# A four-layer graph network on one core: the attention layer's values and first steps move into the layer before it

## What was changed

- `stage_aggregate`, which served layers 1 and 2, becomes `stage_second` and `stage_softmax`, both unrolled instead of looped.
- In `stage_second` the score of the next layer is a 257th column of the projection (weights times `a2`), where GpSimd multiplied and VectorE summed before; its last two blocks' values are made by VectorE, and the maximum and the powers of two come at its end.
- In `stage_softmax` every pair of blocks (4 tiles) gets its attention values as soon as it is projected: each node has a power of four of its own, relative to nothing but a floor that the first two tiles' maximum sets. The first eight tiles' row scores are stored, the score rows and the masks are loaded, and ScalarE makes the steps of the first four groups. The last pair is finished in `stage_attend`.
- In `stage_attend` the power is shifted by the true maximum only in the mask's pattern; one row factor `bq` multiplies only the second sum (two factors `ab` multiplied both before). Statistics are spread over three heads, ScalarE normalizes, a block later and with scale and offset; GpSimd makes four steps of a head instead of three, from head 1 instead of head 3. In the last head ScalarE takes the low sums out, and half of the last block's normalization.

```diff
-def stage_aggregate(net, kind, x_old, x_new, w_next, a3):
+def stage_second(net, x_old, x_new, w_next):
...
-                    c.step(dve.tensor_reduce(f[:], v32[:, :, 0:D], AX.X, ALU.add))
-                    c.join()
-                    c.step(dve.tensor_scalar(tiles(net.k2, row), f[:], LOG2E, ROUND, ALU.mult, ALU.add))
+                c.step(dve.tensor_scalar(k2, score_sums, LOG2E, ROUND, ALU.mult, ALU.add))
...
+def pair_scores(net, dve, c, q):
...
+    c.step(dve.tensor_scalar(kk, s, LOG2E / 2.0, ROUND, ALU.mult, ALU.add))
+    c.join()
+    c.step(dve.scalar_tensor_tensor(kk, kk, ROUND, net.floor16[:], ALU.subtract, ALU.max))
+    c.join()
+    c.step(dve.scalar_tensor_tensor(net.rd[:, 0], kk, -LN4_HI, s, ALU.mult, ALU.add))
+    c.join()
+    c.step(dve.scalar_tensor_tensor(net.rd[:, 0], kk, -LN4_LO, net.rd[:, 0], ALU.mult, ALU.add))
+    c.step(dve.scalar_tensor_tensor(net.rd[:, 1], s, SLOPE, net.top16[:], ALU.mult, ALU.subtract))
+    c.step(dve.tensor_scalar(pair_tiles(net.s_less, q), s, -1.0, None, ALU.mult))
+def pair_exps(net, act, q):
...
+    act.activation(net.e[:], net.rd[:], ACT.Exp, bias=net.lift[:]).then_inc(net.exps, 1)
+def pair_products(net, pool, q):
+    pool.wait_ge(net.exps, q + 1)
+    at_least(pool, net.low_done, 2 * q)
+    for pn in range(2):
+        pool.tensor_tensor(net.v2[:, pn], net.WhB[:].rearrange("p t h f -> p (t h) f"),
+                           net.e[:, pn].rearrange("p (n o) -> p n o", o=1).broadcast_to([P, 2 * TB * H, FH]), ALU.mult)\
+            .then_inc(net.v2_ready, 1)
+def pair_hi(net, act, q, pn):
+    act.wait_ge(net.v2_ready, 2 * q + pn + 1)
+    act.activation(pair_values(net, q, pn, 0), net.v2[:, pn], ACT.Copy, scale=1.0 / LOW).then_inc(net.hi_done, 1)
+def pair_lo(net, dve, q, pn):
+    dve.wait_ge(net.hi_done, 2 * q + pn + 1)
+    dve.wait_ge(net.v2_ready, 2 * q + pn + 1)
+    dve.scalar_tensor_tensor(pair_values(net, q, pn, 1), pair_values(net, q, pn, 0), -LOW, net.v2[:, pn],
+                             ALU.mult, ALU.add).then_inc(net.low_done, 1)
+def make_steps(net, act, g, j, h):
...
+def stage_softmax(net, x_old, x_new, w_next, a3, s_rows):
...
+                    if b >= 4 and b % 2 == 0 and k in (1, 3):
+                        pair_hi(net, act, b // 2 - 2, k // 2)
...
+                    if k == 5 and b >= 3 and b % 2:
...
+                        pair_exps(net, act, b // 2 - 1)
...
+                    if b >= STEPS_AT and k in STEP_K:
+                        g, j = b - STEPS_AT, STEP_K.index(k)
...
+                        last = make_steps(net, act, g, j, 0)
...
+                    if k == 4 and b >= 3 and b % 2:
+                        dve.wait_ge(scored, b - 1)
+                        q = b // 2 - 1
+                        pair_scores(net, dve, Steps(dve, net.parts_ready, q * PAIR_STEPS), q)
+                    if k in (4, 6) and b >= 4 and b % 2 == 0:
+                        pair_lo(net, dve, b // 2 - 2, k // 2 - 2)
...
 def stage_attend(net, x_old, out, s_rows):
...
-    OWN = (1, 4, 7)
+    OWN = (1, 3, 5, 7)
...
-            return n >= H - 1 and j == QJ - 1 and k in OWN
+            return n >= 1 and j == QJ - 1 and k in OWN
...
+                    if h == 0 and b >= 2 and 2 <= k < 6:
+                        norm(b - 2, range(2 * k - 4, 2 * k - 2))
...
-                dve.tensor_tensor(u[:], u[:], net.ab[:, b * IT:(b + 1) * IT, h]
-                                  .rearrange("p t (s o) -> p t s o", o=1).broadcast_to([P, IT, 2, FH]), ALU.mult)\
-                    .then_inc(joined, 1)
+                dve.tensor_tensor(u[:, :, 1], u[:, :, 1], net.bq[:, b * IT:(b + 1) * IT, h:h + 1]
+                                  .broadcast_to([P, IT, FH]), ALU.mult).then_inc(joined, 1)
...
-                    if n < H - 1:
-                        if k in (2, 5):
-                            values(first_unit[n + 1] + k // 5)
-                        if k in (4, 7):
-                            values_lo(first_unit[n + 1] + k // 7)
-                    if n:
+                    if n == 0:
+                        if k == 0:
+                            row_factors()
+                        if k in (1, 2):
+                            pair_lo(net, dve, QLAST - 1, k - 1)
+                        if k in (5, 6):
+                            pair_lo(net, dve, QLAST, k - 5)
+                    else:
...
-                    if h == 0 and b:
-                        if k in (5, 6):
-                            statistics(b - 1, range((k - 5) * 4, (k - 4) * 4))
-                        if k == 7:
+                    if b:
+                        if h < 3 and k == 5:
+                            statistics(b - 1, range(3 * h, min(3 * h + 3, IT)))
+                        if h == 2 and k == 6:
                             moments(b - 1)
-                    if h == 1 and b:
-                        if k == 5:
+                        if h == 3 and k == 5:
                             root(b - 1)
-                        if k in (6, 7):
-                            norm(b - 1, range((k - 6) * 4, (k - 5) * 4))
```

More of the change, by code:

```diff
@@ L642, in _ @@
                 node(n)
[L645 to L652, removed]
-def stage_aggregate(net, kind, x_old, x_new, w_next, a3):
[L663 to L673, removed]
+def stage_second(net, x_old, x_new, w_next):
+    nc, ps, K, nb, nt = net.nc, net.ps, net.K, net.NBLK, net.NT
+    raw, strips, raw_ready = net.strips[1]
+    FW = D + 2
+    net.start(net.AT_FREE)
+    hi = net.take("hi", [P, RING, JC, RB], F16)
+    lo = net.take("lo", [P, RING, JC, RB], F16)
     xn = net.take("xn", [P, 2, TB, D], F32)
     xr = net.take("xr", [P, 2, TB, D], F32)
-    if dense:
-        assert net.at <= net.arena + net.AT_RAW
-        net.start(net.AT_RAW + net.size(raw.shape, F32))
+    xt_hi = net.take("xt_hi", [P, TB, DC, P], F32R)
+    xt_lo = net.take("xt_lo", [P, TB, DC, P], F32R)
+    h = net.take("h", [P, TB, D], F32)
+    assert net.at <= net.arena + net.AT_RAW
+    net.start(net.AT_RAW + net.size(raw.shape, F32))
     y = net.take("y", [P, TB, D], F32)
@@ L683, in stage_aggregate @@
     sd, r0, r1 = (net.take(name, [P, TB], F32) for name in ("sd", "r0", "r1"))
[L684 to L715, removed]
+    v32 = net.take("v32", [P, TB, D + 1], F32)
+    g, rr = (net.take(name, [P, TB], F32) for name in ("g", "rr"))
+    wa = net.take("wa1", [P, DC, 2], F32)
+    k_top = net.take("k_top", [P, 1], F32)
+    k_top_all = net.take("k_top_all", [P, 1], F32)
+    k_one = net.take("k_one", [1, 1], F32)
+    e2 = net.take("e2", [P, nt], F32)
+    bits = net.take("bits", [P, nt], I32)
+    net.start(net.AT_S1)
+    S = net.take("S1", [P, nt, 2 * D], F16)
+    net.start(net.AT_V2)
+    V2 = net.V = net.take("V2", [P, nt, 2, D + 1], F16)
+    SUMS, RESID, STATS, ROOT, APPLY = 1, 2, 2 * TB, 5, TB
     AT_RESID = SUMS
@@ L720, in stage_aggregate @@
     AT_TURNED = AT_APPLY + APPLY
-    SC = 4 if dense else 1
+    E = AT_TURNED + 1
+    SC = 3
     WEIGHTS = K // 2
+    OUT = 1.0 / (UP_ADJ * UP_ACC)
+    end = nb - 1
     rows = lambda x: x.rearrange("(b t p) f -> b p t f", t=TB, p=P)
-    tiles = lambda m, row: m[:, ds(TB * row.b, TB)]
+    tiles = lambda m, b: m[:, TB * b:TB * b + TB]
     turned_tiles = ps[:, 4].rearrange("p (t c n) -> p t c n", t=TB, c=DC)
+    score_sums = ps[:, 5:5 + TB, D]
     with ExitStack() as ctx:
[L729 to L736, removed]
+        xr_ready = sems(ctx, nc, "a", "xr0 xr1")
+        kept = sems(ctx, nc, "a", "kept0 kept1")
+        (w_in, whi_ready, wlo_ready, hi_ready, lo_ready, pe_done, evac_done, sd_ready, chain, turned, xhi_ready,
+         projected, resident, scored, root_ready, v_ready, vhi_ready, vlo_ready, s_hi, s_lo, wa_ready,
+         top_turned, top_done, powers) = sems(
+            ctx, nc, "a", "w whi wlo hi lo pe evac sd chain turned xhi projected resident scored root v vhi vlo "
+                          "shi slo wa ttop top pow")
         blk = ctx.enter_context(nc.Block())
@@ L740, in _ @@
         def _(sp):
[L741 to L747, removed]
-                for k in range(K):
[L750 to L784, removed]
+            def load(n):
+                sp.dma_start(raw[:, n % RING], strips[n // K, n % K]).then_inc(raw_ready[n % RING], 16)
@@ new lines, in keep @@
+            def keep(b):
+                sp.wait_ge(chain, b * E + AT_TURNED)
+                sp.dma_start(rows(x_new)[b], xn[:, b % 2]).then_inc(kept[b % 2], 16)
+            sp.dma_start(y[:], w_next.rearrange("(c p) f -> p c f", p=P)).then_inc(w_in, 16)
+            for b in range(nb):
+                at_least(sp, chain, (b - 2) * E + AT_STATS)
+                sp.dma_start(xr[:, b % 2], rows(x_old)[b]).then_inc(xr_ready[b % 2], 16)
+                for k in range(K):
+                    n = b * K + k
+                    if n + RING < nb * K:
+                        sp.wait_ge(lo_ready, n + 1)
+                        load(n + RING)
+                    if k == K - 1 and b:
+                        keep(b - 1)
```

(281 more changed lines are left out.)

823 lines of the change are left out of this document (495 added, 328 removed).

## The program it belongs to

```
layer 0: relu(adj @ (x @ W) + b)
layer 1: node = h @ W1; relu(adj @ sum_k(node_k * (h @ W2_k)) + node @ b)
layer 2: h = x @ w; f_dst = (h @ w_a) @ a[2:]
         relu(softmax(f_src[:, None] + f_dst[None, :], where adj > 0) @ h)   # f_src cancels in the softmax
layer 3: Wh = einsum('nd,hdo->nho', x, W)                                    # 4 heads of 64
         e = leaky_relu(s_i[:, None] + s_j[None, :], 0.2)                    # per head
         concat over heads of softmax(e, where adj != 0, diagonal included) @ Wh
```

## Where the time went without the edit

| | us |
|---|---|
| median of three (lowest, highest) | 2301.67 (2301.12, 2302.14) |
| the profiled execution's own time | 2302.34 |
| its span | 2300.6 |
| TensorE busy in the span | 2180.1 (95%) |
| VectorE busy | 1795.3 (78%) |
| ScalarE busy | 955.5 (42%) |
| GpSimd busy | 255.8 (11%) |
| TensorE busy between 1420 and 1460 us, the handover into the third layer | 22.57 of 40 |
| TensorE busy from 2286.00 us to the end | 0 of 14.6 |

### Its profile

One profiled execution on the slowest core, in us unless ns is written; L12 is line 12 of the kernel. 1 busy time (PEld: TensorE's weight loads), 2 busy tenths in 40 slices (PEclk: granted clock), 3 DMA queues, 4 the chain that ended last, 5 costly groups with the idle time before them and its releaser, 6 DMA issues. The chain is left out here.

```text
span 2300.6 us, 47472 instructions
## 1 busy us (share of the span) xinstructions
PE 2180.1 (95%) x17869; PEld 1445.7 (63%) x17869; DVE 1795.3 (78%) x3762; ACT 955.5 (42%) x1046; POOL 255.8 (11%) x101
## 2 busy tenths in 40 slices
PE   8999999999999999999999998899985889999997
PEld 3544456444444444444666665788875779999987
DVE  8887874666667667667777676788867999999998
ACT  5444443000000000003555564100018899999994
POOL 0000000000000000000111111000000034445533
PEclk9999999999999999999999999899997999999998
DMA  9878872000000001003666664233341030312210
GB/s 337 267 235 285 257 255 92 10 10 19 10 10 19 10 10 55 1 0 114 195 217 206 211 210 139 81 101 95 99 137 45 14 98 25 92 58 58 84 38 20
DMA packets 206672, 242.62 MB, mean 105 GB/s; under 512 B 10598, under 2 KB 171688, under 8 KB 206504
## 3 DMA queue, kind: packets, MB, share of 16 engines
q1 hardware_dynamic: 206504, 240.46, 33.7%
HBM read 206.80 MB, written 33.62 MB: 105 GB/s over the span
## 5 line engine op out<-in xcount | busy, mean ns | idle before, releaser
L1273 DVE SCALAR_TENSOR_TENSOR acc<-ps,NN,acc 128x256 f32<-128x256 f32 x992 | 426.3, 478 | 194.5 <-PE ps L1307 172.7
L1727 PE MATMUL ps<-V,m_pos 128*128 128x130 f16 x4096 | 491.1, 220 | 63.9 <-DVE m_neg L1561 52.0
L1510 ACT ACTIVATE step<-s_bc,s_less 128x1024 int8<-128x1024 f32 x473 | 495.1, 1135 | 11.1 <-DVE m_neg L1561 11.1
L1729 PE MATMUL ps<-V,m_neg 128*128 128x130 f16 x4096 | 490.7, 221 | 0.0
L1727 PEld LDWEIGHTS ps<-V,m_pos 128*128 128x128 fp8e5 x4096 | 401.8, 98 | 76.4 <-DVE m_neg L1561 75.1
L1729 PEld LDWEIGHTS ps<-V,m_neg 128*128 128x128 fp8e5 x4096 | 398.1, 97 | 0.0
L1307 PE MATMUL ps<-w2hi,HT_hi 128*128 128x512 f16 x1024 | 388.1, 379 | 0.8 <-PEq L266 0.8
L1307 PE MATMUL ps<-w2hi,HT_lo 128*128 128x512 f16 x1024 | 388.1, 379 | 0.0
L1307 PE MATMUL ps<-w2lo,HT_hi 128*128 128x512 f16 x1024 | 388.1, 379 | 0.0
L1150 PE MATMUL ps<-S,hi 128*128 128x512 f16 x992 | 327.4, 381 | 5.2 <-DVE lo L929 5.2
L1152 PE MATMUL ps<-S,lo 128*128 128x256 f16 x1024 | 277.6, 274 | 0.0
(11 more groups left out here) (184 smaller groups left out, 2342.0 us busy)
## 6 DMA issues: line engine op xcount, KB each, us to landing
raw<-in_adj_t SPq DMA_DIRECT2D x256, 512.0 KB, 4.8
mask<-m SPq DMA_DIRECT2D x64, 256.0 KB, 5.6
raw<-mask SPq DMA_DIRECT2D x128, 128.0 KB, 2.1
M<-mask SPq DMA_DIRECT2D x32, 512.0 KB, 4.3
w2raw<-in_w SPq DMA_DIRECT2D x32, 256.0 KB, 2.9
xr<-x SPq DMA_DIRECT2D x32, 256.0 KB, 3.9
x<-xn SPq DMA_DIRECT2D x32, 256.0 KB, 2.6
s_bc<-s_rows SPq DMA_DIRECT2D x16, 512.0 KB, 4.4
```

The lines of the kernel that those rows point to most:

```text
L1273: dve.scalar_tensor_tensor(acc[:, n], ps[:, n % 8, k * D:(k + 1) * D], weight, acc[:, n], ALU.mult, ALU.add).then_inc(chain, 1)
L1510: last = act.activation(step[:, g % AHEAD, :, j], strips(s_bc[:, h % 2]), ACT.Sign, bias=net.s_less[:, jt:jt + 1, h], scale=-1.0)
L1727: pe.matmul(ps[:, t, 0:W2], m_pos[:, slot, t // 2, j, part].bitcast(F8), V[:, h, jt, 0].rearrange("p q f -> p (q f)"), start=go, stop=stop)
L1729: return pe.matmul(ps[:, t, W2:2 * W2], m_neg[:, slot, t // 2, j, part].bitcast(F8), V[:, h, jt, 1].rearrange("p q f -> p (q f)"), start=F ...
```

## Timing with the edit

The edit saved 0.94% of the run time.

The changed kernel takes 2279.75 us (2278.79 to 2281.59) beside 2301.72 us before: a ratio of 0.9906, 95% interval 0.9889 to 0.9923. It is 22 us faster, less than half of the 53 forecast and outside the range.

A forecast was written before the change was run, and what follows sets the result against it. It took VectorE as full in attention heads with statistics and normalization, TensorE as never idle in the third layer. Savings of 12 + 30 + 9 + 2 + 4 less 4 lost give 53 us: 2248 us, range 2230 to 2268.

The forecast's parts named there:

- The wait before the attention's first matmul: Between TensorE's last projection and first attention matmul: only some 10 to 12 us of work should remain, 12 us saved.
- Heads 0 to 3: First four attention heads: VectorE and ScalarE no longer make values there, 126 us instead of 159, 30 us saved.
- Later heads: Heads where VectorE is full: spread statistics, halved factor multiply, normalization on ScalarE win 3 us in each of three blocks, 9 us.
- Handover into the third layer: Passage into the third layer: 4 us saved, an estimate.
- Tail: End of the kernel: a shorter tail saves 2 us, an estimate.
- The third layer: VectorE's added low halves and small instructions, about 1.7 us a block against some 2.9 of room; 4 us lost allowed.
- The way to be slower that the prediction named: Third layer: in-order waits for GpSimd and ScalarE delay VectorE 4 us a block, 64 us, about 2312 us; slower 0.05.

## Review

### Why the prediction was wrong

The main cause of the measured outcome: the last layer gained about what was forecast, 55 us, and the third layer lost 36.9 us, because GpSimd's two new products in it (the multiplications that make the attention values of a pair of blocks) hold VectorE's instructions in every second block, TensorE waits 3.05 us for the block, and then runs for a while at the lower clock (granted 0.50 between 1549 and 1550 us), which costs 1.6 us more. With the same products started two of a block's eight chunks later the kernel took 2250.5 us instead of 2279.8, close to the 2248 forecast, and with the products cut to one of 65 columns 2249.3 us. With the low 16-bit halves of the values, which VectorE makes, taken away instead, it took 2276.4 us.

- **The wait before the attention's first matmul, forecast 12 us saved: 16.1 measured.** The mechanism was right, as the two traces read; no run took it apart. From the last projection to the first attention matmul 24.1 us became 8.0, since values, steps and scores are ready (the values of seven of the eight pairs of blocks, where the prediction counted fifteen sixteenths).
- **Heads 0 to 3, forecast 30 us saved: 28.7 measured.** Without values to make between the masks, the stretch from the first matmul to the row factor of head 3 went from 159.4 to 130.8 us.
- **Later heads, forecast 9 us: 10.0 measured.** Four heads take 124.6 us (1894.08 to 2018.68) where they took 127.7; no run separated the statistics' place, the smaller multiply and the normalization on ScalarE.
- **Handover into the third layer, forecast 4 us: 3.7. Tail, forecast 2 us: 0.3.** Both were estimates without a working, so that the first came out is no proof of a mechanism. ScalarE now has half of the last normalization and the low sums, but the last chain still runs through VectorE's eight statistics (2.7 us) and the output's store.
- **The third layer, forecast 4 us lost: 36.9 measured. This is the step that failed.** The prediction counted VectorE's room as idle time per block, 39 us idle in 220, some 2.9 us a block, and found that 1.7 us of new work fit. The work did fit: with the products cut to one column of 65 and all of the new VectorE instructions in place, a pair of blocks takes 32.86 us, 0.4 more than before, and the layer loses 3.6 us, as forecast. What was left out is what GpSimd's products do to VectorE. A 128x256 scaling of the mask took 2.02 us instead of 0.35 and a 128x2 square, a step of the normalization, 1.70 instead of 0.16 while a product ran: 3.2 us in one block, on a chain from the block's end to its transpose that had less than that to spare. A pair became 37.72 us long instead of 32.48: 3.05 us idle, 1.6 us of slower matmuls behind it and the 0.4 us that small products leave too are nearly all of it. Seven times that is 36.7 of the 36.9 us.
- **The way to be slower that the prediction named** was in-order waits of VectorE for GpSimd and ScalarE, 4 us in every block. GpSimd's products were the right suspect, the mechanism was not: VectorE waited for no semaphore of GpSimd or ScalarE, and with small products, ScalarE's exponentials kept, the loss was gone. It came inside single instructions, in every second block.

The Trainium skill's page "SBUF — State Buffer", section "Who interferes with whom", has the rule: VectorE and GpSimd share a pair of ports under an exclusive lock, and the one issued second blocks fully. A VectorE instruction in a two-port mode takes part in it; one with two SBUF inputs does so against a GpSimd instruction that reads SBUF, not against one that only writes it. This case's traces agree that the held one waits for the whole of the other: the square, with two inputs, ended with the product (1.70 us instead of 0.16), and where twelve scalings went first it was GpSimd that waited, 6.41 us for two products instead of 4.01. Which was issued first the recorded starts do not tell: ten of those twelve scalings started after the product that waited for them. A scaling has one tensor and a column of scalars as inputs. A fill by GpSimd, which reads nothing, held one too (2.02 us, in the run with the products cut to one column), so by that rule it would be the two-port mode; no run shows the mode itself.

What stays open: the 0.4 us a pair of blocks that remain with small products, and how much of the 55 us in the last layer belongs to which edit; neither was tried.

### What to carry to other kernels

Before work is given to an idle GpSimd, look at which VectorE instructions will run beside it and whether one of them lies on a chain that TensorE waits for; idle time summed over a block does not tell. Moving the products by two of a block's eight chunks was worth 29 us of 2280, with the same work. In a trace, an instruction of two numbers per partition that takes 1.7 us, with no wait shown, is the sign: look for what another engine ran until the moment it ended.

### What the runs showed of the hardware

- A VectorE instruction can be held until an instruction of GpSimd ends, however small it is: 128x2 numbers took 1.70 us. The trace shows it as a long instruction, not as a wait. So VectorE's busy time rose in part by being held: from the busy times of 1480 to 1700 us and the length of a pair, a block has some 13.4 us of it before, 14.5 with small products and 16.5 after (estimates).
- A reciprocal of 128x2 numbers, with one input, ran in 0.15 us while the second product was running; the square with two inputs, right behind it, did not.
- It goes both ways: beside twelve scalings that went first, two products of GpSimd took 6.41 us instead of 4.01. A fill by GpSimd, which reads nothing, held a scaling for 2.02 us instead of 0.35.
- After an idle stretch of 3.04 us TensorE's granted clock fell to its lower level, 0.50 (1.2 GHz), between 1549 and 1550 us, single matmuls taking 0.42 us instead of 0.27, and was back at 1.00 (2.4 GHz) by 1552.97. This did not follow every time: behind one of seven like stretches in the run without the low halves the clock stayed at 1.00. After idle stretches of 0.72 us 32 such matmuls and what lies around them kept their pace (16.29 us to the next transpose).
